# Pairwise field products on one Trainium2 core: a third of the feature units in the batch layout, seven dense pieces, one multiply per group unit

### What is the reference?

```python
iu, ju = jnp.triu_indices(32, k=1)
p, q = x[:, iu, :], x[:, ju, :]
z = jnp.einsum('bpe,fpe,bpf->bp', p, kernel, q)       # x: 1024 x 32 x 64
h = jnp.concatenate([z, dense_ctx], axis=1)            # 496 + 16 = 512
h = jnp.maximum(h @ W_top1 + b_top1, 0.0)              # 512 x 512
h = jnp.maximum(h @ W_top2 + b_top2, 0.0)              # 512 x 256
y = h @ W_top3                                         # 256 x 1
```

### Which lines change?

- Of the 24 feature units of a tile, every third becomes a cross unit C: the same 16 pairs, with the batch on the partitions. TensorE does two matmuls of 512 columns; VectorE multiplies the unit by the raw rows of group j in one operation of 1024 elements; its 16 cells are summed along the row, not by TensorE. A tile has 16 F, 8 C and 8 B units.
- The pairs within a group are dealt anew, so that each bank multiplies a window of 448 adjacent columns of the raw rows: a B unit is one VectorE operation. Its matmuls are cut into more, smaller passes over the same 448 columns a bank.
- ScalarE still sums both banks of the B units, 112 cells a tile. The sums of the C units are shared out: VectorE takes both banks by `tensor_reduce` in tile 0, and in later tiles bank 1 of each and bank 0 of two of the eight; ScalarE takes the other six banks. So VectorE has 16 reduces of 512 elements in tile 0 and 10 in each later tile, 86 in all, and ScalarE 112 cells in tile 0 and 160 in each later tile, 1232 in all (896 before).
- A burst of selector sums is four units; each product is summed as two halves of 256 columns over four column groups. The z block has two parts of features and two of row sums (it had three and one).
- The dense layers of quarters 0 to 2 run as seven single-bank pieces, eight units apart, in the bank of the transposes; before, as four pieces in the unit ring.
- The unit order, the times of the fills, and the ring of row products (7, was 6) are set anew.

```diff
+CROSS_UNITS = _UNITS[1::3]
+F_UNITS = [x for n, x in enumerate(_UNITS) if n % 3 != 1]
-BURST = 6
+BURST = 4
-CELLS = (
-    ([(6, f) for f in range(6)] + [(0, 1)],
-     [(7, f) for f in range(7)]),
-    ([(2, 0), (2, 1), (2, 3)] + [(4, f) for f in range(4)],
-     [(3, 0), (3, 1), (5, 4)] + [(5, f) for f in range(4)]),
+FIRST = (
+    ((3, 3, 3, 7, 1, 1, 1), (0, 0, 6, 6, 6, 2, 2)),
+    ((7, 7, 5, 5, 5, 7, 7), (2, 4, 4, 0, 0, 0, 4)),
 )
+CELLS = [[[(first, cell + n) for cell, first in enumerate(firsts)] for n, firsts in enumerate(banks)] for banks in FIRST]
...
+def vector_sums(unit):
+    kind, t, u = unit
+    if kind == "B":
+        return ()
+    return (0, 1) if u % VSTEP == 0 or t < EARLY else (1,)
+VSTEP = 4
+EARLY = 1
...
-PIECES = 4
-PIECE_BANKS = (2, 2, 2, 1)
+LAYER1, LAYER2 = H1 // P, H2 // P
+PIECES = LAYER1 + LAYER2 + 1
...
+            def cross_multiply(t, u):
+                out, product = side_slot(("C", t, u))
+                rows = raw[:, (t * GROUPS + CROSS_UNITS[u][1]) % RING, :]
+                nc.vector.tensor_tensor(out, product, rows.unsqueeze(1).broadcast_to([P, 2, W]),
+                                        ALU.mult).then_inc(prod_done, 1)
+            def vector_sum(unit, n):
+                cells, begin = side_cells(unit)
+                dve.wait_ge(prod_done, COUNT[unit])
+                nc.vector.tensor_reduce(zb[:, unit[1], begin + n * cells:begin + (n + 1) * cells],
+                                        prod_a[:, NTH[unit] % ARING, n, 0:cells * EMBED].rearrange(
+                                            "p (c w) -> p c w", w=EMBED),
+                                        mybir.AxisListType.X, ALU.add).then_inc(vector_summed, 1)
...
-                if part == 0:
-                    cells_times(0, 6, 0)
...
-                else:
-                    cells_times(0, 2, 0)
-                    cells_times(3, 4, 0)
...
+                windows = bass.AP(tensor=rows.tensor, offset=rows.offset,
+                                  ap=[list(rows.ap[0]), [EMBED, 2], [1, CW]])
+                nc.vector.tensor_tensor(out[:, :, 0:CW], product[:, :, 0:CW], windows, ALU.mult).then_inc(prod_done, 1)
...
+            def cross_transform(t, u):
...
+                for n in range(2):
+                    rows = slice(n * EMBED, (n + 1) * EMBED)
+                    last = nc.tensor.matmul(product[:, n, :], xt[rows, slot_of(t, k), :], k_sb[rows, COL["C", k, j]],
+                                            start=True, stop=True)
```

More of the change, by code:

```diff
@@ L19 @@
 TRING = 3
-ARING = 6
-F_UNITS = [(k, j) for k in range(GROUP, PACKS) for j in range(k // GROUP)]
+ARING = 7
+_UNITS = [(k, j) for k in range(GROUP, PACKS) for j in range(k // GROUP)]
+CROSS_UNITS = _UNITS[1::3]
+F_UNITS = [x for n, x in enumerate(_UNITS) if n % 3 != 1]
 B_UNITS = [(g, part) for g in range(GROUPS) for part in range(2)]
-NF, NBU = len(F_UNITS), len(B_UNITS)
-BURST = 6
+NF, NC, NBU = len(F_UNITS), len(CROSS_UNITS), len(B_UNITS)
+NU = NF + NC + NBU
+BURST = 4
 FRING = 2 * BURST
@@ L69, with z_slot, last_pack @@
     _begin = _at
-    for _m in range(_k // GROUP * GROUP):
-        COL["F", _k, _m] = slice(_at, _at + P)
-        _at += P
+    for _j in range(_k // GROUP):
+        if (_k, _j) in CROSS_UNITS:
+            COL["C", _k, _j] = slice(_at, _at + W)
+            _at += W
+        else:
+            for _m in range(GROUP * _j, GROUP * (_j + 1)):
+                COL["F", _k, _m] = slice(_at, _at + P)
+                _at += P
     PACK_COLS[_k] = slice(_begin, _at)
 KCOLS = _at
-def z_slot(u, n):
-    at = 2 * u + n
-    return at % 3, at // 3
+def z_slot(u, n, half):
+    at = (2 * u + n) * 2 + half
+    return at % 4, at // 4
 def units_of(t):
     feature = [("F", t, u) for u in range(NF)]
+    cross = [("C", t, u) for u in range(NC)]
     batch = [("B", t, u) for u in range(NBU)]
[L90 to L98, removed]
-    if t < TILES - 1:
-        every = NF // NBU
-        return [x for n in range(NBU) for x in batch[n:n + 1] + feature[every * n:every * (n + 1)]]
-    return [x for n in range(NBU) for x in batch[n:n + 1] + feature[n:n + 1]] + feature[NBU:]
+    if t < SORTED:
+        return sorted(batch + cross + feature, key=last_pack)
+    mixed = [x for n in range(NC) for x in (cross[n], feature[2 * n], batch[n], feature[2 * n + 1])]
+    if t < TILES - 1:
+        return mixed
+    return [x for n in range(NC) for x in (cross[n], batch[n], feature[n])] + feature[NC:]
+def last_pack(unit):
+    kind, t, u = unit
+    if kind == "B":
+        return GROUP * B_UNITS[u][0] + GROUP - 1
+    return F_UNITS[u][0] if kind == "F" else CROSS_UNITS[u][0]
+SORTED = 3
 UNITS = [x for t in range(TILES) for x in units_of(t)]
 COUNT = {unit: n + 1 for n, unit in enumerate(UNITS)}
-TILE_DONE = [max(COUNT["F", t, NF - 1], COUNT["B", t, NBU - 1]) for t in range(TILES)]
+TILE_DONE = [NU * (t + 1) for t in range(TILES)]
 ROUND_DONE = [COUNT["F", r // ROUNDS, (r % ROUNDS + 1) * BURST - 1] for r in range(LAST)]
@@ L127, in fills_of @@
         return [(groups[0], 0)] + [((p,), first_use(p) - 1) for p in range(base + GROUP, base + PACKS)]
-    if t == 1:
+    if t in PAIRS_AT:
         pairs = [(p, p + 1) for p in range(base + GROUP, base + PACKS, 2)]
[L130 to L133, removed]
+        return [(packs, begin + n) for packs, n in zip(groups[:1] + pairs, PAIRS_AT[t])]
     if t == 3:
@@ L169, with last_bank, tile_sums, side_cells @@
 SCHEDULE = schedule()
[L172 to L179, removed]
+PREP_COUNT = {use: n + 1 for n, use in enumerate(x for x in SCHEDULE if x[0] in ("fill", "turn", "piece"))}
+TURNS = UNITS + [("piece", QUARTERS - 1, piece) for piece in range(0, PIECES, 2)]
 TURN_OF = {who: a for a, who in enumerate(TURNS)}
+def last_bank(piece):
+    return TURN_OF["piece", QUARTERS - 1, piece // 2 * 2] % TRING, piece % 2
 def scalar_schedule():
-    out, halves, units = [], [], 0
+    out, banks, units = [], [], 0
     for x in SCHEDULE:
-        if x[0] in ("F", "B"):
+        if x[0] in ("F", "C", "B"):
             units += 1
[L190 to L193, removed]
+            if banks and (units % 8 in HALF_AT or x[1] < EAGER):
+                out.append(banks.pop(0))
+            if x[0] != "F":
+                banks += [("sum", *x, n) for n in range(2) if n not in vector_sums(x)]
         else:
             if x[0] == "turn":
-                out += halves
-                halves = []
+                out += [y for y in banks if y[2] <= 2 * x[1] + 1]
+                banks = [y for y in banks if y[2] > 2 * x[1] + 1]
             out.append(x)
     return out
+EAGER = 1
+HALF_AT = (0, 1, 2, 4, 5, 6)
 SCALAR_SCHEDULE = scalar_schedule()
+SCALAR_COUNT = {x[1:]: n + 1 for n, x in enumerate(x for x in SCALAR_SCHEDULE if x[0] == "sum")}
+def tile_sums(t, counts):
+    return max(n for x, n in counts.items() if x[1] <= t)
+def side_cells(unit):
+    kind, _, u = unit
+    if kind == "C":
+        return 2 * GROUP, P + u * 4 * GROUP
+    return NCELLS, B_UNITS[u][0] * GROUP_SUMS + 2 * B_UNITS[u][1] * NCELLS
 def build(nc, ids, tables, kmat, dense, w1, b1, w2, b2, w3, sel, ident, y):
@@ L327, in copy_z @@
                 act.wait_ge(summed, (t + 1) * ROUNDS)
[L328 to L342, removed]
+                if q >= 2:
+                    act.wait_ge(prep_done, PREP_COUNT["piece", q - 2, LAYER1 - 1])
@@ new lines, in copy_z, with sum_bank @@
+                nc.scalar.activation(zt[:, q % 2, :, half * P:(half + 1) * P], z_ps[:, 0:ZBLOCKS * P], ACT.Copy).then_inc(z_copied, 1)
+            def sum_bank(*who):
+                unit, n = who[:3], who[3]
+                cells, begin = side_cells(unit)
+                act.wait_ge(prod_done, COUNT[unit])
+                for f in range(cells):
+                    product = prod_a[:, NTH[unit] % ARING, n, f * EMBED:(f + 1) * EMBED]
+                    at = begin + n * cells + f
+                    last = nc.scalar.activation(product, product, ACT.Copy, accum_out=zb[:, unit[1], at:at + 1])
+                last.then_inc(scalar_summed, 1)
@@ L363, in copy_layer @@
-                if piece == PIECES - 1:
-                    act.wait_ge(layer_copied, piece_count(q, piece))
+                if q < QUARTERS - 1:
+                    source, copied = prep_ps[:, 0:QB], prep_copied
+                    act.wait_ge(prep_done, PREP_COUNT["piece", q, piece])
+                else:
+                    slot, n = last_bank(piece)
+                    source, copied = t_ps[:, slot, n, 0:QB], layer_copied
+                    act.wait_ge(layer_done, piece + 1)
+                if piece < LAYER1:
+                    nc.scalar.activation(h1[:, piece, :], source, ACT.Relu,
+                                         bias=b1_sb[:, piece:piece + 1]).then_inc(copied, 1)
+                elif piece < LAYER1 + LAYER2:
+                    m = piece - LAYER1
+                    nc.scalar.activation(h2[:, m, :], source, ACT.Relu, bias=b2_sb[:, m:m + 1]).then_inc(copied, 1)
+                else:
```

(121 more changed lines are left out.)

113 lines of the change are left out of this document (44 added, 69 removed).

### What did one profiled run look like?

One profiled execution on the slowest core, in us unless ns is written; L12 is line 12 of the kernel. 1 busy time (PEld: TensorE's weight loads), 2 busy tenths in 40 slices (PEclk: granted clock), 3 DMA queues, 4 the chain that ended last, 5 costly groups with the idle time before them and its releaser, 6 DMA issues.

```text
span 434.5 us, 13849 instructions
## 1 busy us (share of the span) xinstructions
PE 410.4 (94%) x5424; PEld 359.1 (83%) x5424; DVE 291.5 (67%) x352; ACT 255.2 (59%) x1880; POOL 241.9 (56%) x260
## 2 busy tenths in 40 slices
PE   0589998999999999989999999999999999999997
PEld 0379886889888788878998888888998988879895
DVE  0247887878697574577888855777888855777720
ACT  1236624964598764475667644766667645989003
POOL 5777777777777777777777777777750000000000
DMA  8781114211111111111111111111110000000000
GB/s 267 264 312 30 29 30 129 73 29 26 31 29 26 29 29 27 27 29 30 29 29 29 28 29 28 29 27 30 29 25 2 2 2 2 2 2 4 2 2 0
DMA packets 12759, 19.28 MB, mean 44 GB/s; under 512 B 6036, under 2 KB 6296, under 8 KB 12568
## 3 DMA queue, kind: packets, MB, share of 16 engines
q0 software_dynamic: 8192, 8.40, 10.6%
q1 hardware_dynamic: 2592, 8.29, 5.4%
q10 hardware_dynamic: 1912, 1.71, 1.3%
HBM read 18.39 MB, written 0.00 MB: 42 GB/s over the span
## 4 chain that ended last, share of the span: by engine, by line
PE 84%; ACT 5%; DVE 4%; POOL 3%; issue 2%; DMA 2%; DVEq 0%
PE t_ps L459 38%; PE z_ps L514 13%; PE t_ps L476 12%; PE t_ps L526 7%; PE z_ps L517 6%; PE prep_ps L488 4%; ACT prod_a L340 4%; PE t_ps L564 3%; POOL raw L294 3%; DVE prod L395 2%; DMA raw<-tbl,ids_sb 1%; DVE prod_a L413 1%; PE t_ps L570 1%; DMA ids_sb<-ids 1%; ACT xt L316 0%
## 5 line engine op out<-in xcount | busy, mean ns | idle before, releaser
L294 POOL DMA_INDIRECT raw<-tbl,ids_sb x256 | 241.7, 944 | 80.6 <-issue 75.6
L340 ACT ACTIVATE prod_a<-prod_a 128x64 f32<-128x64 f32 x896 | 214.8, 243 | 77.0 <-DVE prod_a L429 76.7
L395 DVE TENSOR_TENSOR prod<-t_ps,xt 128x1024 f32<-128x1024 f32 x192 | 223.3, 1216 | 28.5 <-PE t_ps L459 25.3
L459 PE MATMUL t_ps<-xt,k_sb 64*128 64x128 f32 x3072 | 197.9, 279 | 2.1 <-DVE prod L395 1.8
L459 PEld LDWEIGHTS t_ps<-xt,k_sb 64*128 64x128 f32 x3072 | 187.8, 190 | 11.8 <-DVE prod L395 4.0
L340 ACT ACTIVATION_READ_ACCUMULATOR prod_a<-prod_a 128x1 f32 x896 | 169.2, 189 | 0.0
L413 DVE TENSOR_TENSOR prod_a<-t_ps,raw 128x768 f32<-128x768 f32 (+2 forms) x96 | 63.0, 684 | 96.0 <-PE t_ps L476 95.6
L514 PE MATMUL z_ps<-prod,sel_sb 128*32 128x384 f32 x768 | 91.4, 491 | 0.0
L517 PE MATMUL z_ps<-prod,sel_sb 128*32 128x128 f32 x768 | 89.9, 274 | 0.0
L517 PEld LDWEIGHTS z_ps<-prod,sel_sb 128*32 128x32 f32 x768 | 81.3, 110 | 0.0
L476 PE MATMUL t_ps<-k_sb,xt 64*128 64x384 f32 (+4 forms) x448 | 67.8, 414 | 0.7 <-ACT xt L316 0.7
(11 more groups left out here) (15 smaller groups left out, 39.1 us busy)
## 6 DMA issues: line engine op xcount, KB each, us to landing
raw<-tbl,ids_sb POOLq DMA_INDIRECT x256, 2.5
k_sb<-kmat SPq DMA_DIRECT2D x4, 768.0 KB, 5.0
k_sb<-kmat SPq DMA_DIRECT2D x4, 512.0 KB, 6.2
k_sb<-kmat SPq DMA_DIRECT2D x4, 448.0 KB, 4.6
k_sb<-kmat SPq DMA_DIRECT2D x4, 256.0 KB, 5.8
w_sb<-w ACTq DMA_DIRECT2D x1, 1024.0 KB
w_sb<-w ACTq DMA_DIRECT2D x1, 512.0 KB
ids_sb<-ids SPq DMA_DIRECT2D x1, 128.0 KB, 2.4
```

The lines of the kernel that those rows point to most:

```text
L294: nc.gpsimd.indirect_dma_start(raw[:, n % RING, begin:begin + EMBED], None, tables[2 * k + f], bass.IndirectOffsetOnAxis(ap=ids_sb[:, t, 2 ...
L340: last = nc.scalar.activation(cells, cells, ACT.Copy, accum_out=zb[:, t, begin + f:begin + f + 1])
L395: nc.vector.tensor_tensor(prod[:, own].rearrange("p n (m b) -> p (n m) b", b=P), t_ps[:, slot].rearrange("p n (m b) -> p (n m) b", b=P), x ...
L459: last = nc.tensor.matmul(t_ps[:, slot, n, i * P:(i + 1) * P], k_sb[rows, cols], xt[rows, x, :], start=True, stop=True)
```

### How long did it take before?

| | before |
|---|---|
| time, median of 3 | 437.27 us |
| time of the profiled execution | 436.5 us |
| its span | 434.5 us |
| TensorE matmuls, busy | 410.4 us (94%) |
| TensorE weight loads, busy | 359.1 us (83%) |
| VectorE, busy | 291.5 us (67%) |
| ScalarE, busy | 255.2 us (59%) |
| GpSimd, busy | 241.9 us (56%) |

### Faster or slower?

New time over old: 0.9857, so faster.

| | before | after |
|---|---|---|
| time, median | 437.26 us (10 runs) | 431.42 us (8 runs, 427.65 to 432.49) |
| ratio after / before | | 0.9857, 95% interval 0.983 to 0.9884 |
| profiled execution, its span | 436.5, 434.5 us | 430.8, 429.0 us |
| TensorE matmuls, busy | 410.4 us (94%) | 395.3 us (92%) |
| weight loads, busy | 359.1 us (83%) | 287.6 us (67%) |

The account below looks back on a forecast made before the run. TensorE was taken as the bound: -27 us of its work, 3 us given back in tile 0 and 4 us lost to queueing, stated as -20 to -23 us, for 415 us, between 406 and 428.

Parts of the forecast that it names:

- selector sums: On TensorE, 19% of 434.5 us, about 0.43 us for each of 192 F units; 64 units lose theirs, -27.5 us.
- VectorE's reduces: Ten reduces a tile at an estimated 0.6 us, within 42 us of VectorE work against about 46.5 us a tile.
- copies and dense pieces that queue behind longer sums: On ScalarE, with TensorE only three units ahead: 1 us loss for many tiles, 4 us in all.
- whether ScalarE keeps up on average: After tile 0, ScalarE has 43 to 44 us of work in about 46.5 us a tile, over 90% full.
- Transforms of the 64 converted units: On TensorE, a C unit's four long matmuls at 0.9 us against an F unit's 1.02 us, saving 6 to 8 us.
- The price of 1.02 us: An F transform on TensorE, sixteen short matmuls, taken as 8.19/8 = 1.02 us.
- More passes in a B unit: On TensorE, B units cut into more passes, estimated at 0.1 us each, +6 us.
- Transposes of row sums: On TensorE, eight more transposes of row sums, +1.5 us.
- The dense layers in seven pieces: Single-bank dense pieces were said to queue behind longer sums; no added TensorE time was given for them.
- Tile 0 was to give back 3 us: In tile 0 TensorE is not full and gathers set the pace, giving back perhaps 3 us of the 27.
- Its rival: ScalarE gates every tile, 43 us plus 7 us of waits, 50 us or more; ends near 440 us; slower: chance 0.07.

### Why was the prediction wrong?

**The main cause.** The change took 28 us of selector sums off TensorE, as forecast, and the row sums that replaced them gave 15.8 us back, in waits of TensorE and, in part, in stretches of it at the half clock. With the kernel after as it is but ScalarE's sums left out, it took 420.94 us in place of 431.42; with VectorE's reduces cut to an eighth as well, 415.65 us. The forecast had reckoned with 4 us for all of this (copies and dense pieces that queue behind longer sums): that is the step that failed, 4 us for 15.8. Its sum without any such loss, 437.3 - 27 + 3 = 413 us, is 2.4 us from what is measured when the row sums are gone, but that is partly luck: TensorE's own work shrank by 21 us and not by 27 (below).

**Where ScalarE's sums stood, more than its load.** The forecast asked whether ScalarE keeps up on average (43 to 44 us of work in 46.5 us) and took a small loss in many tiles. ScalarE was indeed up to 95% busy (47.27 us of 50, from 350 to 400 us), and there its sums cost nothing: tiles 4 to 7 are alike within 0.3 us with and without them. The 10.5 us were lost mainly in two places. Tile 3 took 55.1 us with the sums and 50.4 us without; tile 0 ended at 75.3 and 71.4 us, though tile 0 varies by 1.8 us between two profiles of the same code. In tile 3 two fills (each four transposes of gathered rows into one PSUM bank, which ScalarE copies out) stand at the same point of the schedule, and ScalarE's copy between them stood behind the sum of a product that VectorE had not yet written. TensorE stood for 3.17 us; the clock fell to 1.2 GHz meanwhile and stayed there for 5.5 us of the work behind it, worth at most 2.8 us. Without the sums the copy still waited for that product and TensorE stood for 1.60 us, and in the kernel before it stood for 1.96 us at the same pair of fills. So the sums added 1.6 us of stand and the half clock, which together come near the 4.7 us that tile 3 lost. Moving one fill four units earlier, and nothing else, gave 427.71 us, with tile 3 at 50.6 us. Putting every sum at least three units behind its product, with the same sums on the same engines, gave 424.88 us, 6.5 us less. At equal mean clock (0.996) this gain was 2.5 to 4.7 us; the rest of it goes with the clock, and whether the order of the sums also caused that is not shown. The 3.9 us still missing to the kernel without ScalarE's sums are, tile by tile, 1.7 us after the last multiply, 1.5 us in tiles 0 and 1 and 0.7 us in tile 3. At the end TensorE stands for 2.28 us at 400.75 us before it transposes the last row sums, for ScalarE's last seven sums ended only at 402.8 us: sums entered late are late where they are needed.

The Trainium skill ("TensorE: Matmul & The Clock Gate", section "Architectural detail: the array is 16× 32×32, not 1× 128×128") says that ScalarE's and VectorE's queues are strictly first in, first out. The stand at 182 us agrees: a copy whose data were ready by 182.4 us began at 184.9 us, behind a sum that could not begin before 183.2 us.

**VectorE's reduces.** They were forecast at 0.6 us and as harmless, VectorE having 42 us of work a tile. They measure 677 ns each as a record and 0.59 us from start to start, so their length was forecast rightly; the harm was not. Cut to an eighth they gave 5.3 us, some 4 of them in tile 0, where TensorE waits for gathers and later has little lead over VectorE: from 50 to 100 us VectorE was busy 47.21 us of 50, where it had been busy 38.23 before the change. Giving six of tile 0's sixteen reduces to ScalarE made it 433.82 us, 2.4 us worse, so the other engine was no place for them either.

**The clock.** The profiled run after has 17.1 us at the half clock before its last microsecond; at half speed that is worth at most 8.5 us. The kernel before shows none. Of the eight timed runs the two fastest, 427.65 and 429.53 us, had a mean clock of 0.996, and those at 0.984 took 432.25 and 432.38 us; but the profiled run, at 0.98, took 430.83 us, so the clock is only part of the spread of 4.8 us. The clock fell to half 1.9 us into the stand at 182.4 us, and stayed full in tile 3 once that stand was cut to 1.3 us. The Trainium skill (same page, section "Part 1: The HAM clock gate (the "warmup" mystery)") says that the clock goes by how busy TensorE has lately been, and a fall within a stand agrees. The length of the stand does not settle it here: at the same two fills, stands of 1.96 us (the kernel before) and 1.99 us (every sum put later) were followed by no fall, and one of 1.97 us (the kernel before with only the pairs within a group dealt anew) by 3.4 us at the half clock. The drop near 24 us is open as well: it shows with and without row sums and in the kernel before with the pairs dealt anew, but not in the kernel before, nor without ScalarE's sums, nor with every sum put later; with one fill moved a drop of 3.4 us came at 53.5 us. Its share of these gains is open.

**TensorE's own sum, term by term.** The time from each matmul's start to the next, given to the kind of work that the first belongs to (us, whole span; waits are within the terms). F is a unit with features on the partitions, C a converted one with the batch there, B a unit of pairs within a group; fills are the transposes of gathered rows, turns those of row sums:

```
                     sums    F + C      B   fills  dense  turns   total
before               89.7    196.1   58.9    28.6   46.7    1.5   421.5
after                61.3    208.4   61.7    32.4   49.9    2.3   416.1
no row sums at all   60.1    197.9   59.8    30.5   49.9    2.3   400.6
```

- Selector sums: -28.4 us, forecast -27.5. Right.
- Transforms of the 64 converted units: forecast -6 to -8 us, because one F unit was priced at 1.02 us and a C unit guessed at 0.9. Without row sums, F and C together take 1.8 us more than F alone did. In tiles 4 to 6, where TensorE is idle for at most 0.2 us in either and the clock is full, 72 F units took 68.6 us before, and 48 F and 24 C units 73.3 us after. Wrong in sign: there a C unit takes 1.01 us and an F unit 1.02 us, where before an F unit took 0.95 us. Four long matmuls are no quicker than sixteen short ones, and an F unit standing alone among other work costs more (0.98 us in a steady stretch after) than one in a run of three (0.91 us before). The price of 1.02 us was read from eight F units in a row at the end of the span, where VectorE took 1.15 us a unit and TensorE can be only three units ahead; it probably holds waits, which was not tested.
- More passes in a B unit: forecast +6 us. With the new deal of pairs within a group (more and smaller matmuls a B unit) alone put into the kernel before, it took 441.28 us against 437.33, +4.0 us. Right in kind, a little large; inside the whole change the B units took 0.9 us more (no row sums) to 2.8 us more (after).
- Transposes of row sums: +0.8 us, forecast +1.5. Right.
- The dense layers in seven pieces: +3.2 us on TensorE, forecast as nothing. All of it is in quarters 0 to 2 (a quarter is two tiles), where the pieces are; the last quarter took the same 11.7 to 11.8 us. This was missed, and why the pieces take longer was not tested.
- Tile 0 was to give back 3 us. It gave back 6.6 us in the kernel after, and nothing once the row sums were gone (67.4 us against 68.7).

The forecast's range ended at 428 us. Its rival, ScalarE as the gate of every tile with 440 us, named the engine that cost most, but by a mechanism that did not occur: tiles 4 to 7 took 46.0 to 48.5 us, not 50 us or more.

### What carries over to other kernels?

When work moves from the bounding engine to one with slack, ask of each instruction on which the bounding engine waits what stands before it in its own engine's order, and whether that can already start there; an average load, even at 95%, does not answer it. A sum that nobody needs soon should be entered well behind its producer, but ahead of the place that needs it, and two fills of one PSUM bank should not follow each other without other work between. Price a converted unit by a row of the same shape and the same neighbours, or give the term no gain.

### What did the runs show of the hardware that was not expected?

- Sixteen fp32 matmuls of 128 columns on two halves of the array already stream like four of 512. In the trace after, the pairs of an F unit start 0.109 to 0.112 us apart; in a C unit the first pair is followed after 0.53 us and the second after 0.43 us, where four F pairs, the same columns, take 0.44 us.
- One engine with up to 47.27 us of work in 50 us cost the bounding engine at most 0.3 us in each of four tiles, while one late copy of 0.57 us went with a stand of 3.17 us; moving the fill behind it took 4.5 us off tile 3, the half clock included.
- Accumulating activations of 64 elements take 0.24 us from start to start, though each one's record (0.24 us) is followed by that of an accumulator read (0.19 us): in the trace the read overlaps the activation before it and the one after it.
